# Eight-stage transformer block on one core per sequence: second attention by token halves, with the two halves of the later stages shifted against each other

## The edit

- The second attention's 8 rounds now hold two pairs of heads and one half of the queries each: rounds 0 to 3 are the first token half, rounds 4 to 7 the second. The queries' projections are made for two pairs at once in the first rounds and kept. Scores take matmuls of 128 columns where they had 256.
- The steps after the attention are listed for each half by itself (`tail`), with planned start times in microseconds, and the whole list is sorted by them: the first half's tail starts among the second half's rounds, the second half's tail 11.2 planned microseconds later.
- The output projection of the attention, the third attention's scores and its weighted sum, and the last feed-forward's down projection are single fp32 matmuls on unsplit operands. The weights of two of them are no longer split.
- Layer norms of these stages only subtract the mean before the turn (`center`); the reciprocal root, now taken for one half, is applied behind the products. The third attention's scaled and biased scores are written to SBUF first. Buffers that shared memory are separate, and the PSUM banks are dealt out by part.

```diff
-WEIGHTS += [("L3k", D), ("L3v", D), ("L2q", INNER), ("L2o", INNER), ("L3q", D), ("L3r", E), ("L3gate", N3), ("L3up", N3), ("L3d", N3)]
+WEIGHTS += [("L3k", D), ("L3v", D), ("L2q", INNER), ("L3q", D), ("L3r", E), ("L3gate", N3), ("L3up", N3), ("L2o", INNER), ("L3d", N3)]
+WHOLE = ("L2o", "L3d")
...
-LOADS += [("L3k", "L2q"), ("L2o", "L3r"), ("L3gate", "L3up"), ("L3d", "L3d")]
+LOADS += [("L3k", "L3r"), ("L3gate", "L3up"), ("L2o", "L3d")]
+WHOLE_LOAD = len(LOADS) - 1
...
+NC = NJ // 2
+NI = NC * TT
+SLOT = 2.8
...
+    def attention():
+
+        s = [(-0.6, ("q", 0)), (-0.5, ("s", 0)), (-0.4, ("e", 0)), (-0.3, ("q", 1))]
+        for n in range(NI + 3):
+            at = SLOT * n
+            s += [(at, ("q", n + 2))] * (n + 2 < NC) + [(at + 0.1, ("p", n))] * (n < NI)
+            s += [(at + 0.4, ("s", n + 1)), (at + 0.8, ("e", n + 1))] * (n + 1 < NI)
+            if 0 <= n - 1 < NI:
+                last = (n - 1) % NC == NC - 1
+                s += [(at + 1.3, ("av", n - 1)), (at + 1.8, ("heads", n - 1))]
+                s += [(at + (2.6 if last else SLOT + 2.2), ("turn_o", n - 1)), (at + SLOT + (0.9 if last else SLOT), ("proj", n - 1))]
+        s += [(SLOT + 2.6, ("m3", 0)), (2 * SLOT + 2.6, ("bias3", 0))] + [(SLOT * (1 + i) + 2.65, ("turn_w", i)) for i in range(K2)]
+        return s
+
+    def tail(j, start):
+
+        s = [(0.0, ("add_proj", j)), (0.4, ("stats", ("f2", j))), (1.0, ("quant_x", (j, 0, 1))), (1.2, ("norm", ("f2", j)))]
+        s += [(1.3 + 0.3 * i, ("quant_x", (j, i, i + 1))) for i in range(1, QX_SCALED)] + [(2.9, ("abs_x", j))]
+        s += [(3.2 + 0.4 * (i - QX_SCALED), ("quant_x", (j, i, i + 1))) for i in range(QX_SCALED, QX_OPS)]
+        s += [(4.3, ("turn", ("f2", j))), (5.2, ("gate2", j)), (5.4, ("gateup2", j)), (7.5, ("quant_h", (j, 0, 1)))]
+        s += [(8.0 + 0.3 * (i - 1), ("quant_h", (j, i, i + 1))) for i in range(1, QH_SCALED)] + [(9.2, ("abs_h", j))]
+        s += [(9.8 + 0.55 * (i - QH_SCALED), ("quant_h", (j, i, i + 1))) for i in range(QH_SCALED, QH_OPS)]
+        s += [(11.5, ("turn_h", j)), (12.5, ("down2", j)), (13.9, ("add_down2", j)), (14.3, ("stats", ("a3", j)))]
+        s += [(14.9, ("center", ("a3", j))), (15.2, ("norm", ("a3", j))), (15.3, ("turn", ("a3", j))), (16.1, ("s3", j)), (16.6, ("p3", j))]
+        s += [(18.5, ("turn_p3", j)), (18.6, ("weight3", j)), (19.3, ("out3", j)), (19.9, ("add_out3", j)), (20.3, ("stats", ("f3", j)))]
+        s += [(20.9, ("center", ("f3", j))), (21.2, ("norm", ("f3", j))), (21.3, ("turn", ("f3", j))), (22.3, ("logits3", j)), (22.4, ("route", ("3", j)))]
+        s += [(24.0, ("ff3", j)), (25.9, ("turn_f3", (j, 0))), (26.3, ("gated3", j)), (27.0, ("turn_f3", (j, 1))), (28.5, ("down3", j)), (29.4, ("add_down3", j))]
+        return [(start + at, step) for at, step in s]
...
-    o += [("norm", "a2"), ("v_low", 2), ("norm_end", "a2"), ("v_low", 3)] + turn("a2") + [("k3_low", 0), ("v3_low", 0), ("bq", 0)] + [("q", 0), ("q", 1), ("s", 0), ("e", 0)]
-    for j in range(NJ + 3):
-        o += [("q", j + 2)] * (j + 2 < NJ) + [("p", j)] * (j < NJ) + [("s", j + 1), ("e", j + 1)] * (j + 1 < NJ)
-        o += [("av", j - 1), ("heads", j - 1)] * (0 <= j - 1 < NJ) + [("turn_o", j - 2)] * (0 <= j - 2 < NJ)
-        o += [("proj", j - 3)] * (0 <= j - 3 < NJ)
-        o += weight_ops(3) + [("m3", 0)] * (j == 4) + [("turn_w", j - 5)] * (5 <= j < 8)
-
-    o += [("add_proj", 0), ("stats", ("f2", 0)), ("quant_x", (0, 0, 1)), ("add_proj", 1), ("stats", ("f2", 1)), ("quant_x", (1, 0, 1))]
-    o += [("quant_x", (j, i, i + 1)) for i in (1, 2) for j in range(TT)] + [("norm", "f2")]
-    o += [("quant_x", (j, i, i + 1)) for i in range(3, QX_OPS - 2) for j in range(TT)] + [("quant_x", (j, QX_OPS - 2, QX_OPS)) for j in range(TT)]
-    o += [("abs_x", j) for j in range(TT)] + [("half_rstd2", 0)] + turn("f2") + [("gateup2", 0), ("quant_h", (0, 0, 1)), ("gateup2", 1), ("quant_h", (1, 0, 1))]
-    o += [("quant_h", (j, i, i + 1)) for i in range(1, QH_OPS - 2) for j in range(TT)] + [("quant_h", (j, QH_OPS - 2, QH_OPS)) for j in range(TT)]
-    o += [("abs_h", j) for j in range(TT)] + both("turn_h") + both("down2") + added("add_down2", "a3")
-
-    o += [("norm", "a3"), ("bias_s3", 0), ("norm_end", "a3")] + turn("a3") + both("s3") + both("p3") + both("turn_p3") + both("out3")
-
-    o += added("add_out3", "f3") + [("norm", "f3"), ("norm_end", "f3")] + turn("f3") + [("logits3", 0), ("route", "3")]
-    o += [("ff3", 0), ("gated3", 0), ("turn_f3", (0, 0)), ("ff3", 1), ("gated3", 1), ("turn_f3", (0, 1)), ("turn_f3", (1, 0)), ("turn_f3", (1, 1))]
-    o += both("down3") + both("add_down3")
+    o += [("norm", "a2"), ("v_low", 2), ("norm_end", "a2"), ("v_low", 3)] + turn("a2") + [("k3_low", 0), ("bq", 0)]
+    planned = attention() + tail(0, SLOT * 5 + 1.3) + tail(1, SLOT * (NI + 1) + 1.3)
+    o += [step for _, step in sorted(planned, key=lambda p: p[0])]
...
+PROJ_BANKS = (7, 6)
+EVERY = tuple(range(BANKS))
+HEADS_ALONE, HEADS_BESIDE = (0, 1, 2, 3, 4, 5), (0, 1, 2, 3, 4)
+TAIL_BESIDE, TAILS = (5, 7), ((5, 7, 0, 1), (2, 3, 4, 6))
+TAIL_STEPS = ("turn", "gateup2", "turn_h", "down2", "s3", "turn_p3", "out3", "logits3", "ff3", "turn_f3", "down3")
...
+                    if not isinstance(n, str):
+                        g.tensor_tensor(HALVES[:, n[1], :], VAR2[:, n[1], :], MHALF[:, :], ALU.pow).then_inc(EV["rstd_ready"], 1)
+                        continue
...
-                    high(("turn_o", k), OTH[:, k % NR, :], "oT_high", n=T)
+                    high(("turn_o", k), OTF[:, k % NR, :], "oT_ready", n=T)
...
-                if step == "half_rstd2":
-                    act.wait_ge(EV["rstd_ready"], norm_no("f2"))
-                    a.activation(HALF_RSTD[:, :], RSTD[:, :], ACT.Copy, scale=0.5).then_inc(EV["gate2_ready"], 1)
...
+                    if not isinstance(k, str):
+
+                        j = k[1]
+                        after(stats_at[j])
+                        V.scalar_tensor_tensor(VAR2[:, j, :], MV[:, j, 1:2].broadcast_to([P, 2]), EPS, FOUR[:, :], ALU.add, ALU.mult)\
+                            .then_inc(EV["var_ready"], 1)
+                        continue
...
+                if step == "center":
+                    n, j = k
+                    after(stats_at[j])
+                    V.tensor_scalar(col(Q, j), col(X, j), MV[:, j, 0:1], None, ALU.subtract).then_inc(EV["normed"], 1)
...
+                if step == "route" and k[0] == "3":
+
+                    j = k[1]
+                    lg = until_filled(dve, "logits3", j)[:, 0:E]
+                    n = mark(V.max(MX[:, j, :], lg))
+                    after(n)
+                    V.tensor_tensor(RT[:, 0, j:j + 1], MX[:, j, 1:2], MX[:, j, 0:1], ALU.subtract)
+                    m = mark(V.max_index(IX[:, j, :], MX[:, j, :], lg))
...
+                    routed3[j] = mark(V.tensor_scalar(G[:, j, :], OH[:, 0, j, :], RT[:, 3, j:j + 1], HALF_SQ[:, j:j + 1], ALU.mult, ALU.mult))
...
-                if step == "turn_o":
-                    low(("turn_o", k), OTL[:, k % NR, :], OTH[:, k % NR, :], "oT_low", "oT_high", k + 1, n=T)
...
+                if step == "gate2":
+                    dve.wait_ge(EV["rstd_ready"], norm_no(("f2", k)))
+                    n = mark(V.tensor_tensor(GATE_RSTD[:, k:k + 1], HALVES[:, k, 0:1], gate(2, 1), ALU.mult))
+                    after(n)
+                    gate2_at[k] = mark(V.tensor_tensor(GATE2[:, k:k + 1], GATE_RSTD[:, k:k + 1], HALVES[:, k, 1:2], ALU.mult))
...
-                if step == "turn_p3":
-                    low(("turn_p3", k), P3L[:, k, :], P3H[:, k, :], "p3_low", "p3_high", k + 1, n=T)
+                if step == "p3":
+                    b = until_filled(dve, "s3", k)
+                    dve.wait_ge(EV["bias3_ready"], 1)
+                    dve.wait_ge(EV["rstd_ready"], norm_no(("a3", k)))
+                    V.scalar_tensor_tensor(S3[:, k, :], b[:, 0:T], HALVES[:, k, 0:1], B3F[:, :], ALU.mult, ALU.add).then_inc(EV["s3_biased"], 1)
+                    dve.wait_ge(EV["s3_biased"], k + 1)
+                    V.tensor_reduce(SM[:, 5, k:k + 1], S3[:, k, :], axis=AX.X, op=ALU.max, negate=True).then_inc(EV["score_max"], 1)
+                if step == "weight3":
+                    dve.wait_ge(EV["p3_exp"], k + 1)
+                    n = mark(V.reciprocal(SM[:, 7, k:k + 1], SM[:, 6, k:k + 1]))
+                    after(n)
+                    weight3[k] = mark(V.tensor_scalar(SM[:, 0, k:k + 1], SM[:, 7, k:k + 1], gate(3, 0), None, ALU.mult))
...
-                    fill(product(b[:, 0:T], wh("L2q", k * P, P), wl("L2q", k * P, P), QTH[:, :], QTL[:, :]), "q", k)
+                    for i in range(2):
+                        c = (2 * k + i) * P
+                        z = product(b[:, i * T:(i + 1) * T], wh("L2q", c, P), wl("L2q", c, P), QTH[:, :], QTL[:, :])
...
-                    pe.wait_ge(EV["q_low"], k + 1)
+                    half, c = divmod(k, NC)
+                    pe.wait_ge(EV["q_low"], c + 1)
```

(134 more changed lines are left out.)

185 lines of the change are left out of this document (90 added, 95 removed), and 8 rows, old and new, of the table EV.

## The computation

```python
x = x + jnp.tanh(g_ffn[1]) * _L1_ffn_ref(_layernorm(x), ...)            # mixture of 8 experts
x = x + jnp.tanh(g_xattn[2]) * _L2_xattn_ref(_layernorm(x), ctx_1024, ...)
x = x + jnp.tanh(g_ffn[2]) * _L2_ffn_ref(_layernorm(x), w_gate, w_up, w_down)
x = x + jnp.tanh(g_xattn[3]) * _L3_xattn_ref(_layernorm(x), ctx_1024, ...)
x = x + jnp.tanh(g_ffn[3]) * _L3_ffn_ref(_layernorm(x), ...)

def _L2_xattn_ref(latents, context, ...):        # 16 heads of 64
    lat, ctx = layernorm(latents), layernorm(context)
    q = (lat @ Wq)                               # 128 -> 1024
    k, v = split(ctx @ Wkv)
    attn = softmax(clip(q @ k.T * D ** -0.5, -11, 11))
    return (attn @ v) @ Wo + bo

def _L2_ffn_ref(x, w_gate, w_up, w_down):        # blocks of 16 rounded to FP4 and back
    gate, y = fp4_linear(x, w_gate), fp4_linear(x, w_up)      # 128 -> 352
    return fp4_linear(silu(gate) * y, w_down)

def _L3_xattn_ref(texto, imagen, ...):           # one head of 128
    q, k, v = texto @ Wq + bq, imagen @ Wk + bk, imagen @ Wv + bv
    return softmax(q @ k.T / sqrt(128)) @ v

def _L3_ffn_ref(x, router, ...):                 # 8 experts of 64, best 2, and a shared one of 128
    coef = top2(softmax(x @ router))
    return sum_e(coef_e * down_e(silu(gate_e(x)) * up_e(x))) + shared(x)
```

## Where the time went without the edit

| | |
|---|---|
| time, median of 3 runs | 150.57 us (150.37 to 151.02) |
| profiled execution: its own time; span of its slowest core | 150.85 us; 149.0 us |
| spans of the 8 cores | 146.6 to 149.1 us |
| PE busy | 102.2 us (69%), 851 matmuls |
| weight loads (PEld) busy | 74.9 us (50%) |
| DVE busy | 107.8 us (72%), 356 instructions |
| ACT busy | 76.6 us (51%), 188 instructions |
| POOL busy | 20.0 us (13%) |
| chain that ended last | DVE 41%, PE 30%, issue 12%, ACT 10%, DMA 3%, POOL 2% |

### Profiler output for the unedited kernel

The page is one execution under the profiler, slowest core; times in us unless marked ns, Lnnn a source line. Parts: engine busy times, 40 slices in busy tenths (PEclk is TensorE's granted clock), DMA queues, the critical chain, the costliest instruction groups (busy, mean ns, idle before and its releaser), DMA issues.

```text
span 149.0 us, 2517 instructions; the slowest of 8 cores (146.6 to 149.1 us)
## 1 busy us (share of the span) xinstructions
PE 102.2 (69%) x851; PEld 74.9 (50%) x851; DVE 107.8 (72%) x356; ACT 76.6 (51%) x188; POOL 20.0 (13%) x41
## 2 busy tenths in 40 slices
PE   0155764596999999994699898882290494629952
PEld 0033423265899999972356676661040382404541
DVE  2567898799247479898568999987859745556682
ACT  3269462164996676316797999930432111414330
POOL 7231001011000000001033543320100001010000
PEclk9999997579999999999758999998555559555699
DMA  4799999990000000000000000000000000000001
GB/s 92 166 281 286 321 322 342 308 325 18 0 0 0 4 0 0 0 0 2 4 0 0 4 0 4 2 4 0 0 0 0 0 2 0 0 0 0 0 4 35
DMA packets 3280, 9.42 MB, mean 63 GB/s; under 512 B 500, under 2 KB 1140, under 8 KB 3268
## 3 DMA queue, kind: packets, MB, share of 16 engines
q1 hardware_dynamic: 3268, 9.26, 20.5%
HBM read 9.13 MB, written 0.13 MB: 62 GB/s over the span
## 4 chain that ended last, share of the span: by engine, by line
DVE 41%; PE 30%; issue 12%; ACT 10%; DMA 3%; POOL 2%; POOLq 0%; SPq 0%; DVEq 0%; ACTq 0%
PE bank L1240 8%; PE bank L1248 6%; PE bank L1138 5%; DVE experts L1004 5%; DVE experts L1000 3%; DMA ctx_turned<-ctx_turned_dram 3%; PE bank L1124 2%; DVE experts L1010 2%; POOL rstd L504 2%; PE bank L1320 2%; PE bank L1126 2%; DVE experts L709 2%; PE bank L1125 2%; DVE x L992 2%; DVE stats L717 1%
## 5 line engine op out<-in xcount | busy, mean ns | idle before, releaser
L1138 PE MATMUL bank<-identity,normed 128*128 128x128 f32 x14 | 4.7, 385 | 20.6 <-DVE normed L839 15.6
L504 POOL TENSOR_TENSOR rstd<-var_eps,minus_half 128x2 f32<-128x2 f32 x8 | 5.6, 695 | 87.4 <-DVE var_eps L820 53.3
L852 DVE TENSOR_TENSOR weights_lo<-weights_stage,weights_hi 128x512 f16<-128x512 f32 (+4 forms) x17 | 9.9, 600 | 9.5 <-ACT weights_hi L536 9.4
L615 ACT ACTIVATE hidden<-bank,vectors 128x256 f32<-128x256 f32 x32 | 13.0, 478 | 6.8 <-PE bank L1240 6.6
L1248 PE MATMUL bank<-experts,hidden 128*128 128x128 f32 x128 | 16.4, 279 | 0.0
L1248 PEld LDWEIGHTS bank<-experts,hidden 128*128 128x128 f32 x128 | 16.0, 192 | 0.5
L1240 PE MATMUL bank<-qT_affine,experts 128*128 128x256 f32 x64 | 15.4, 386 | 0.0
L1138 PE MATMUL bank<-identity,experts 128*128 128x128 f32 x36 | 8.4, 337 | 10.0 <-DVE experts L755 5.7
L527 ACT ACTIVATE experts<-bank 128x256 f16<-128x256 f32 (+3 forms) x24 | 9.5, 405 | 10.0 <-PE bank L1138 9.2
L1138 PEld LDWEIGHTS bank<-identity,normed 128*128 128x128 f32 x14 | 2.2, 157 | 23.5 <-DVE normed L839 10.9
L1240 PEld LDWEIGHTS bank<-qT_affine,experts 128*128 128x128 f32 x64 | 11.6, 190 | 1.4
(11 more groups left out here) (276 smaller groups left out, 296.9 us busy)
## 6 DMA issues: line engine op xcount, KB each, us to landing
experts<-experts_dram SPq DMA_DIRECT2D x8, 512.0 KB, 12.6
weights_stage<-weights_dram SPq DMA_DIRECT2D x2, 640.0 KB, 19.2
weights_stage<-weights_dram SPq DMA_DIRECT2D x2, 512.0 KB, 7.2
weights_stage<-weights_dram SPq DMA_DIRECT2D x1, 580.0 KB, 19.7
fp_weight_rows<-fp_rows_dram SPq DMA_DIRECT2D x1, 576.0 KB, 17.0
weights_stage<-weights_dram SPq DMA_DIRECT2D x1, 424.0 KB, 6.3
weights_stage<-weights_dram SPq DMA_DIRECT2D x1, 320.0 KB, 19.7
bias_rows<-bias_rows_dram SPq DMA_DIRECT2D x1, 131.2 KB
```

Source lines behind the costliest of these rows:

```text
L615: z = a.activation(HF[:, k % NH, i * T:(i + 1) * T], b[:, i * T:(i + 1) * T], ACT.Gelu, bias=VEC[:, m:m + 1], scale=1.0)
L852: V.tensor_tensor(WL[:, c:c + n], STAGE[:, c:c + n], WH[:, c:c + n], ALU.subtract).then_inc(piece_low, 1)
L1138: i = nc.tensor.transpose(b[0:rows, n * P:(n + 1) * P], src, IDENT[:, :])
```

## Timing with the edit

New time over old: 1.0769, so slower.

| | before | after |
|---|---|---|
| time, median of 5 runs | 150.84 us (150.37 to 151.66) | 162.52 us (161.32 to 163.3) |
| ratio, 95% interval | | 1.0769 (1.0721 to 1.0817) |
| profiled execution: its own time; span of its slowest core | 150.85 us; 149.1 us | 162.52 us; 160.4 us |

The kernel became 7.7% slower, 11.7 us. The forecast was 140.5 us and a range of 134 to 148 us. The spans of the changed kernel spread more by core, 156.2 to 160.4 us, and follow the granted clock (0.895 to 0.797); where a comparison hangs on that, the core is named.

What follows compares the result with a forecast made beforehand. The prediction took full VectorE and ScalarE to bound the attention, and a chain paying each step twice to bound the later stages. 150.6 - 13 + 3.5 - 0.5 = 140.6 us; forecast 140.5 us, range 134 to 148 us.

Steps and rivals of the forecast that it cites:

- 13 us off the end: Stages after the attention: shifting the token halves makes them take 34 us in place of 47, a gain of 13 us.
- 3.5 us lost in the attention: Second half's four attention rounds, beside the first tail's VectorE work, grow from 11.5 to some 15 us.
- 0.5 us from the fp32 products: Unsplit fp32 products save about 1 us of VectorE passes; fp32 and smaller score matmuls take about 0.5 us back.
- the rival: First tail's waits hold up the softmax in program order: 11 us more, 8 us gained, 154 us; slower 0.08.
- One tail by itself: Second half's tail alone needs half the busy time, 15.3 us, and all the waits, 16.5 us: 32 us.
- The first tail's collisions: The first half, some 11 us ahead, still takes turns on VectorE during the second tail: 2 us added.
- Each step is paid twice in a row: Later stages, 102 to 149 us: both halves go side by side through one chain, as two successive 0.48 us operations show.

## Review

### Why the prediction was wrong

The forecast was 140.5 us: 13 us off the end, 3.5 us lost in the attention, 0.5 us from the fp32 products. Measured were 162.5. The main cause: the two token halves do not run freely beside each other, because each engine takes its steps from one list in order, so that a step of one half that waits for its own chain holds up the steps of the other half behind it. With the second half's tail left out, and the first half's in its shifted place, the attention still took 10.4 us more (36.6 us from its first low part to the second half's addition to x, against 26.2 with the tail behind it). With copies of the tail's operations in its place, on scratch data and without the waits of its chain on VectorE, it took 3.8 us more. The other 6.6 us come with the waits: 5.0 us of them are idle time of VectorE, with the lower TensorE clock in it, and 1.5 us are VectorE operations that took longer beside GpSimd.

The slowest cores, cut at the same instructions (us):

| | kernel before | changed | no interaction |
|---|---|---|---|
| start to the first round's low part | 77.1 | 78.4 | 78.4 |
| to the second half's addition to x | 26.0 | 36.6 | 26.2 |
| to the end of the last addition | 44.0 | 43.4 | 36.9 |
| sum | 147.1 | 158.4 | 141.5 |

"No interaction" takes its first row from the changed kernel and the other two from the run with one tail alone behind the attention; it is a bound, not a kernel. The change of 11.3 us is thus 1.3 + 10.6 - 0.6. Point by point:

- "The attention's second four rounds grow by 3.5 us": 10.4 us. The mechanism that I counted, work on full engines, was sized right (3.8 us with the copies). Left out were the waits. In the trace the values for ScalarE's last casts are clipped at 100.56 us and the casts start at 103.45 us, behind the first tail's magnitude and eviction. That such waits hold up the softmax stood in the prediction as the rival, with 154 us; slower had a chance of 0.08. Its 11 us for the attention came true (10.6); its 8 us gained at the end did not (0.6), which is why the kernel is slower still.
- "One tail by itself takes half the busy time and all the waits, 15.3 + 16.5 = 32 us": 36.9 us alone. VectorE's busy time was close (16.7 us for 15.3), its idle time was not: 20.3 us in place of 16.5. The 16.5 us had been measured with two halves in the chain, where each filled part of the other's waits; they also held the 2 us behind the last addition, and between the same additions it is 14.5 us.
- "The first tail's collisions cost the second 2 us": 6.5 us (43.4 against 36.9). With both tails shifted behind the attention, and nothing else beside them, they took 42.7 and 43.7 us. VectorE was busy in only 23.2 of the last 43.4 us of the changed kernel, so this is argued to be waiting too; no run took the waits out here. On this point the forecast took the engines' capacity for the limit.
- "Each step is paid twice in a row, so a shift takes 13 us off": both tails step by step in pairs took 43.6 to 44.5 us, one alone 35.6 to 37.0, so the second half costs 8 us and not 13. The most that a shift can take off the end is some 8 us, and only with no collision at all. The stretch of the attention alone is more than that.
- "The fp32 products give 0.5 us net": not seen. Put into the kernel before by themselves, three of the four gave 151.3 us against 150.4, ratio 1.004 (1.0003 to 1.0077), even or slightly worse.
- Not foreseen: the rewritten list costs even without the shift. With both tails behind the attention, 1.2 planned us apart, the kernel took 158 us; when each step of one tail directly followed the same step of the other, the part behind the attention fell from 48.2 to 44.5 us (43.6 on one core), by the traces and without a ratio of runs. The first round's low part comes 1.3 us later than before; in the chain of waits the twelve matmuls of the second and third query projections, each now made for two pairs of heads, stand between the first scores and the first casts (74.05 to 76.74 us, at a granted clock of 0.50), where the kernel before has three. That is read from the chain and was not tried by itself.

The Trainium skill, "Perfetto Trace Analysis", section Roofline, calls a kernel latency-bound when matmul and HBM use are both low. The trace of the changed kernel from 115.0 to 158.4 us agrees for the memory side, with DMA at a share of 0.01, and for the matmuls in part: weight loads are busy 16.3 and matmuls 26.8 of 43.4 us, these at a granted clock of 0.58.

What stays open: how the 6.6 us divide into waiting itself and the lower clock (in the changed kernel three cores with the clock at 0.50 from 103 to 115 us take 36.6 us and the five others 34.2 to 34.4, which puts the clock at 2 us or more); what the half rounds, the norms behind the products and the third attention's scores cost by themselves; and whether a list with every step of the attention ahead of every wait of the tail would gain. Three steps put ahead gained nothing (163.7 us): the last round's low part came 3.7 us behind the one ahead of it in place of 7.0, and the attention ended no earlier, as its product with the values then stood behind the first tail's turn and products. Of the changes of the order, only the tail placed behind the attention gave the attention its pace back.

### What to carry to other kernels

Before two chains are laid beside each other in one program order, count for each step of the denser one what stands ahead of it in the list of its engine, and when that becomes ready: in the last rounds here the delay was mostly such waits (5.0 us of VectorE's idle time against 3.8 us for the work). The idle time of a chain that two halves share must not be taken for the idle time of one; a run with one half left out gives that number at once. Compare planned start times with the chain's real steps: here the tail's last addition was planned 29.4 us behind its first and began 36.6 us behind it with the tail alone. Whether a longer plan would have kept the halves apart was not tried.

### What the hardware showed

Whether three of the products ran as fp16 high and low parts or as single fp32 matmuls made 0.4% here (151.3 against 150.4 us): the last down projection of one half as fp32 matmuls took 1.13 us at a granted clock of 1.00 (2.4 GHz), against 0.85 us for twelve of its fifteen fp16 matmuls in the kernel before, and a VectorE pass of about 0.7 us went away for it. In the changed kernel eight of its ten records took 1.69 us at a granted clock of 0.65, in part at the lower level (1.2 GHz). The chain of waits, first of the kernel before with fp32 products, then of the changed kernel:

```profile
143.96 1.13 PE bank L1371 x10
```

```profile
156.35 1.69 PE bank L1429 x8
```

VectorE slows down beside GpSimd. The same low part, and the same clips, in the changed kernel with GpSimd's half of the split at another time and at the same time:

```profile
90.90 0.75 DVE L1052 TENSOR_SCALAR experts<-experts 128x512 f32<-128x512 f32 x2
97.65 0.69 DVE L1056 TENSOR_TENSOR experts<-experts 128x512 f16<-128x512 f32 x1
...
98.85 1.42 POOL L552 TENSOR_TENSOR experts<-experts 128x512 f16<-128x512 f32 x1
98.89 1.67 DVE L1052 TENSOR_SCALAR experts<-experts 128x512 f32<-128x512 f32 x2
...
104.14 1.15 POOL L552 TENSOR_TENSOR experts<-experts 128x512 f16<-128x512 f32 x1 [3.86 <-ACT experts L669]
104.61 1.23 DVE L1056 TENSOR_TENSOR experts<-experts 128x512 f16<-128x512 f32 x1 [0.73 <-ACT experts L669]
```

The low part took 0.69 us with only a 128x2 operation of GpSimd's beside it, and 1.23 us beside GpSimd's half of the split. The two clips took 0.75 us at 90.90 us and 1.67 us at 98.89 us, beside GpSimd. The Trainium skill, "GPSIMD Engine Reference", section Key points, says that GpSimd shares its SBUF interfaces with VectorE and collides with instructions that have two SBUF inputs or use a two-port mode. The subtraction has two SBUF inputs and agrees with it (1.23 against 0.69 us); in which mode the clips ran no run here shows.
